# Moving sums of turned x, swapping products M1 and M3, and moving one tile's statistics in a fused attention and feed-forward layer

## What was changed

`x2_sum` gets another order (0 is now the form of Q4, 1 that of M3), and sum 0 runs in chunk 6 ahead of a q-v product, sums 1 and 2 ahead of `qv_product(14)`. Two buffers of x sums change places, so that sum 0 doesn't write where casts of x still lie. The slab sums of chunk 6 move behind `inverse(7, 0)`. From group 1 on M1 comes ahead of M3. Tile 11's statistics come right behind its addition, and tile 12's addition ahead of the first x sum.

```diff
-GRP_ORDER = ("M5", "N2", "M3", "M1", "Q4", "M7", "N6")
+GRP_ORDER = ("M5", "N2", "M1", "M3", "Q4", "M7", "N6")
+GRP_ORDER0 = ("M5", "N2", "M3", "M1", "Q4", "M7", "N6")
 def _grp_done(c, name):
-    return 7 * c + GRP_ORDER.index(name) + 1
+    return 7 * c + (GRP_ORDER if c else GRP_ORDER0).index(name) + 1
...
-    x2t = [... o_x1T + (8192, 12288, 0)[i] ...]
+    x2t = [... o_x1T + (0, 12288, 8192)[i] ...]
...
         def group(c):
-            e.wait_ge(s_x2, 1)
             e.wait_ge(s_g5, c + 1)
-            group_product(c, "M3")
-            e.wait_ge(s_x2, 3)
+            if c == 0:
+                e.wait_ge(s_x2, 2)
+                group_product(c, "M3")
+                e.wait_ge(s_x2, 3)
             e.wait_ge(s_w6, c + 1)
             e.wait_ge(s_gw, c + 1)
             group_product(c, "M1")
+            if c > 0:
+                group_product(c, "M3")
             group_product(c, "Q4")
...
         def x2_sum(i):
-            e.wait_ge(s_hev, 2 * NT)
+            e.wait_ge(s_hev, 2 * (12 if i == 0 else NT))
-            out, a, b = ((x2t[1], x2_block(0, 1), x2_block(1, 1)), (x2t[2], x2_block(1, 0), x2_block(0, 0)),
+            out, a, b = ((x2t[2], x2_block(1, 0), x2_block(0, 0)), (x2t[1], x2_block(0, 1), x2_block(1, 1)),
...
             for i in range(2):
                 if 3 <= c < 7:
                     cast(2 * c + 2 + i)
+                if c == 6 and i == 1:
+                    x2_sum(0)
                 qv_product(2 * c + i)
...
-        x2_sum(0)
-        for i in range(2):
-            slab_sum(6, i)
+        x2_sum(1)
+        x2_sum(2)
         qv_product(14)
         slab_difference(0)
-        x2_sum(1)
-        x2_sum(2)
         qv_product(15)
         group_pre(0)
         x2_sum(3)
         x2_sum(4)
         inverse(7, 0)
         slab_difference(1)
-        for i in range(2):
-            slab_sum(7, i)
+        for i in range(4):
+            slab_sum(6 + i // 2, i % 2)
         group_final(0, 0)
...
         y1_add(11)
+        stats(11, s_y1)
+        y1_add(12)
         x_sum(0, 0)
-        y1_add(12)
         x_sum(0, 1)
         x_sum(0, 2)
         y1_add(13)
         x_sum(0, 3)
         x_sum(0, 4)
         y1_add(14)
-        stats(11, s_y1)
         y1_add(15)
```

More of the change, by code:

```diff
@@ L45, in _wout_bank @@
     return (4 if t <= 7 else (0, 6, 2, 4, 6, 0, 2, 4)[t - 8]) + n
-GRP_ORDER = ("M5", "N2", "M3", "M1", "Q4", "M7", "N6")
+GRP_ORDER = ("M5", "N2", "M1", "M3", "Q4", "M7", "N6")
+GRP_ORDER0 = ("M5", "N2", "M3", "M1", "Q4", "M7", "N6")
 GRP_AB = (6, 2, 0)
 GRP_CD = (0, 6, 2)
-X2_ORDER = ("M3", "Q4", "M1", "M7", "N6")
+X2_ORDER = ("Q4", "M3", "M1", "M7", "N6")
 def _grp_done(c, name):
-    return 7 * c + GRP_ORDER.index(name) + 1
+    return 7 * c + (GRP_ORDER if c else GRP_ORDER0).index(name) + 1
 def _grp_bank(c, which):
@@ L157, in _build_nc @@
     pr = at16("t_p", o_t + 8192, 2 * 1024)
-    x2t = [at16(f"t_x2t{i}", o_x1T + (8192, 12288, 0)[i], 2048).rearrange("p (k t) -> p k t", t=TG) for i in range(3)]
+    x2t = [at16(f"t_x2t{i}", o_x1T + (0, 12288, 8192)[i], 2048).rearrange("p (k t) -> p k t", t=TG) for i in range(3)]
     w6 = [at16(f"t_w6{i}", o_x1T + 4096 + 1024 * i, 512) for i in range(2)]
```

## The computation

```python
# x: (2, 8192, 1024); 16 heads of 64; feed-forward width 3072, int8-valued weights
qkv = x @ W_qkv.T + b_qkv                  # q and v are used
cq, cv = haar(q, 3 levels), haar(v, 3 levels)   # along the sequence
prod = [cq[j] * weight_q[:, j] * cv[j] * weight_v[:, j] for j in range(3)] + [cq[3] * cv[3]]
x = layernorm(x + inverse_haar(prod) @ W_out.T + b_out)
gate, up = x @ (w_gate / 127).T, x @ (w_up / 127).T
x = layernorm(x + (silu(gate) * up) @ (w_down / 127).T)
```

## Where the time went without the edit

| | before |
|---|---|
| time, median of 3 | 633.87 us (633.71 to 634.6) |
| profiled execution's own time | 633.94 us |
| span in the profile, slowest core (all cores) | 632.4 us (629.8 to 632.4) |
| TensorE matmul busy | 612.3 us, 97% |
| VectorE busy | 501.5 us, 79% |
| ScalarE busy | 298.4 us, 47% |
| mean granted clock of TensorE, cores | 0.997 to 0.999 |

### Profiler output for the unedited kernel

The page is one execution under the profiler, slowest core; times in us unless marked ns, Lnnn a source line. Parts: engine busy times, 40 slices in busy tenths (PEclk is TensorE's granted clock), DMA queues, the critical chain, the costliest instruction groups (busy, mean ns, idle before and its releaser), DMA issues.

```text
span 632.4 us, 10506 instructions; the slowest of 8 cores (629.8 to 632.4 us)
## 1 busy us (share of the span) xinstructions
PE 612.3 (97%) x2916; PEld 283.2 (45%) x2973; DVE 501.5 (79%) x796; ACT 298.4 (47%) x632; POOL 86.7 (14%) x131
## 2 busy tenths in 40 slices
PE   6999999999999999999999999999999999999995
PEld 3655534444444444444444444444444444444443
DVE  2368787677977889889999997888887777899954
ACT  2535537666874554555553111255455555521212
POOL 2651000400001111011001101221100100011101
PEclk9999999999999999999999999999999999999999
DMA  8999994491512933113107031413321221001211
GB/s 186 223 236 232 157 157 81 107 160 68 101 33 113 366 133 122 67 67 132 69 1 134 0 135 51 149 67 135 122 78 68 97 103 68 1 1 45 89 68 66
DMA packets 35241, 67.82 MB, mean 107 GB/s; under 512 B 19184, under 2 KB 19184, under 8 KB 34672
## 3 DMA queue, kind: packets, MB, share of 16 engines
q0 software_dynamic: 13248, 46.14, 29.1%
q1 hardware_dynamic: 21648, 20.98, 11.2%
q10 hardware_dynamic: 288, 0.03, 0.0%
HBM read 45.12 MB, written 8.39 MB: 85 GB/s over the span
## 4 chain that ended last, share of the span: by engine, by line
PE 90%; DMA 4%; DVE 3%; issue 2%; SPq 0%; ACT 0%; DVEq 0%; POOL 0%; ACTq 0%; POOLq 0%
PE pb L642 45%; PE pb L649 21%; PE pb L544 8%; PE pb L509 7%; PE pb L479 6%; DMA t_xr<-xn 3%; PE pb L499 1%; PE pb L465 1%; DMA t_w<-wgu 1%; DVE t_x2t L1082 0%; SPq L323 0%; DVE t_xr L1307 0%; DVE t_bst L1123 0%; DVE t_w L1160 0%; DVE t_w L1156 0%
## 5 line engine op out<-in xcount | busy, mean ns | idle before, releaser
L642 PE MATMUL pb<-t_x1T,t_w 128*128 128x512 bf16 x750 | 172.9, 379 | 1.7 <-DVE t_w L1160 0.7
L642 PEld LDWEIGHTS pb<-t_x1T,t_w 128*128 128x128 bf16 x768 | 74.8, 98 | 92.1 <-issue 3.0
L649 PE MATMUL pb<-t_wd,t_h 128*128 128x512 bf16 x376 | 84.9, 379 | 0.4
L928 ACT ACTIVATE t_sg<-pb 128x512 f32<-128x512 f32 x96 | 57.1, 595 | 29.5 <-DVE pb L1288 29.5
L642 PE MATMUL pb<-t_tx,t_w 128*128 128x512 bf16 x283 | 65.5, 379 | 1.6 <-DVE pb L1281 1.1
L642 PE MATMUL pb<-t_x1n,t_w 128*128 128x512 bf16 x283 | 65.6, 379 | 0.3
L649 PE MATMUL pb<-t_tf,t_hs 128*128 128x512 bf16 (+1 forms) x296 | 64.9, 370 | 0.3
L649 PEld LDWEIGHTS pb<-t_wd,t_h 128*128 128x128 bf16 x384 | 37.5, 98 | 45.3
L544 PE MATMUL pb<-t_wo,t_mix 128*128 128x512 bf16 x251 | 56.3, 379 | 0.3
L380 POOL DMA_DIRECT2D t_w<-wgu x24 | 13.5, 561 | 266.7 <-PE pb L642 173.7
L479 PE MATMUL pb<-t_xh,t_slab 128*128 128x512 bf16 x201 | 45.3, 379 | 0.4
(11 more groups left out here) (120 smaller groups left out, 841.7 us busy)
## 6 DMA issues: line engine op xcount, KB each, us to landing
t_w<-wgu POOLq DMA_DIRECT2D x24, 768.0 KB, 4.0
t_xr<-xn SPq DMA_DIRECT2D x16, 512.0 KB, 14.4
t_xr<-bout POOLq DMA_DIRECT2D x16, 512.0 KB, 46.4
y<-t_yb SPq DMA_DIRECT2D x15, 512.0 KB, 2.7
t_w<-wgu POOLq DMA_DIRECT2D x24, 256.0 KB, 3.0
t_wd<-wd POOLq DMA_DIRECT2D x4, 1536.0 KB, 8.8
t_slab<-wq POOLq DMA_DIRECT2D x8, 256.0 KB, 14.0
t_slab<-wv POOLq DMA_DIRECT2D x8, 256.0 KB, 16.4
```

What stands on the lines that cost most here:

```text
L642: mm = e.matmul(pb[bank], w[:, 128 * kk:128 * (kk + 1)], x[:, kk, :], start=(opens and kk == 0), stop=(kk == 3), skip_group_check=True)
L649: mm = e.matmul(out, left[:, c], right[:, c], start=(opens and c == 0), stop=(c == NK - 1), skip_group_check=True)
L928: e.activation(out=sg[i], in_=pb[bank], func=AF.Silu, bias=0.0, scale=S_DEQ).then_inc(s_silu, 1)
```

## Measured

Run time stayed within half a per cent, up by 0.22%.

The changed kernel takes 635.37 us (median of 20; lowest 634.46), against 634.07 us for the kernel before (median of 20). The ratio is 1.0022, with a 95% interval of 1.0014 to 1.003: slower by about 1.4 us, where 1.7 us were forecast to be won.

A forecast was written before the change was run, and what follows sets the result against it. TensorE, busy 97% of the span, was taken as the bound, so only its gaps could be won: -0.5 us in the groups and -1.2 us at tile 11, -1.7 us, giving 632.2 us from 633.87, range 631.0 to 633.4.

The forecast's parts named there:

- Bound and first group: TensorE busy 97% of the span; in the first group M1's 1.27 us wait for its subtraction goes, 1.3 us won.
- Second group: Four slab sums ahead of its chain: chain ends at 93.7 at best, TensorE waits about 2.3 us, first group's gain lost.
- 0.6 us: Second group: its products were to end some 0.6 us later than before, after TensorE's wait of about 2.3 us.
- Groups 2 to 7: M1 with two products behind it hides the copy M7 waits for: 0.17 us each, 1.0 us in six.
- Tile 11: First gate product M1g: statistics and tile 12's addition move into VectorE's 3.50 us of waiting; whole 1.2 us gap goes.
- The sum: Whole kernel: 0.5 us won in the groups plus 1.2 us at tile 11, 1.7 us faster.
- The strongest way to slower: Group 1's chain slips another 1.5 us, later groups wait 0.3 us each for subtractions: about 635.3 us; chance of slower 0.04.

## Afterwards

### Why the prediction was wrong

**Main cause.** The change does win 3.4 us of gaps, and gives back 5 us, by two mechanisms. First, it also removes 14 waits from TensorE's program, which had always been met. That shortens its code, a 16 KB code fetch then falls into the 1 MB weight load that opens the second half, and the load takes 4.8 to 5.4 us instead of about 4.1, with TensorE waiting for it (1.4 to 1.9 us, before 0.5 to 0.8 and 1.4 on one core). With only these waits put back the changed kernel went from a ratio of 1.0022 to 0.9998; the kernel before with only these waits removed went to 1.0036 (637.02 us). Second, VectorE has four slab sums, two more than before, ahead of the chain of steps that the second group's product M1 needs. That chain ends 0.3 us later than before while TensorE arrives 1.2 us earlier and has no product M3 left to do meanwhile, so it waits 2.45 us, and on six of eight cores a stretch at half clock follows, 1.7 us more. With the slab sums moved behind the chain the second group fell from 13.80 us (or 12.11) to 9.50; with both mended the kernel took 630.81 us, ratio 0.9947.

**Bound and first group: right.** The prediction had TensorE as the bound and 1.3 us won in the first group, by sums that no longer delay the subtraction. It was 1.17 us (6.61 us for the group instead of 7.78).

**Second group: the mechanism right, two sizes wrong.** It said that the chain behind the slab sums stays where it was, that TensorE waits about 2.3 us, and that the products end 0.6 us late. The chain didn't quite stay: its last subtraction started at 93.34 us instead of 93.03. The wait was 2.45 us, the end 0.99 us late on the cores that kept their clock (a group 2.16 us longer, less the 1.17 us). The term of the sum that failed is this "0.6 us": it was 0.4 us short even at full clock, and it had no clock in it. TensorE stood still for 2.45 us in a stage that had been dense; on six cores its clock fell to 1.2 GHz, on the slowest one 1.0 us after it had started again, and the end was 2.7 us late there.

**Groups 2 to 7: right.** A gap of 0.17 us ahead of M7 in each was to go, 1.0 us; they became 1.05 us shorter. M1 ahead of M3 is a gain wherever the subtraction is in time; in the second group, where it isn't, the swap lengthens the stage by 0.7 us (12.11 us against 11.41 with M3 first).

**Tile 11: right.** 1.2 us was forecast. The first gate and up block became 1.14 to 1.25 us shorter, and this part alone took 633.4 us against 634.3, ratio 0.9981.

**The sum: wrong.** It was 0.5 us won in the groups and 1.2 us at tile 11. It took each stage for itself and all later stages as they were, and so had no term for the weight load at 401 us, over 200 us behind the last stage that it dealt with, which became about 1 us slower. Of the roughly 3 us between forecast and measurement, the ratio with and without the 14 waits gives them 1.5 us, of which about 1.1 us is seen in the stage that ends with the load (73.6 to 73.8 us with the waits, 74.4 to 75.0 without) and the rest isn't assigned; the half clock is 1.7 us on the cores that fell. The strongest way to slower that was named (later groups waiting for their subtractions) didn't occur.

**What was read and what was not.** The removed waits stood in the diff, and were passed over as free. That holds where they stand (groups 2 to 7 took 56.98 us with them and without) and not for where the code fetches land. The Trainium skill ("Runtime: NRT & Kernel Launch", Instruction fetch mechanics) says that the code of an engine is refilled in blocks of 16 KiB over a DMA queue, and that this is mostly hidden. The first agrees with the trace: queue 8 carries 25 packets, 0.41 MB, and its packet in question moves when TensorE's program alone changes. The second doesn't hold for a load that TensorE waits for: the two kernels compared with and without the 14 waits were 1.5 and 2.3 us slower without them.

**What stays open.** That the code packet slows the load because it occupies one of the 16 DMA engines that the load needs is argued and wasn't isolated; no run moved the packet without changing TensorE's program. Two things in the traces fit it: the load's tail, whose last packets come one behind the other over 1.1 us, and the lengths. The load less the packet's own duration is 3.8 to 4.2 us on 27 of the 32 cores that have the packet inside, as long as the load is without it, and 4.5 to 4.9 us on the other five. Nor is it shown why 14 instructions move the packet by 5 us (from 4.2 us ahead of the load to 0.5 us behind its start), or why a wait of the same length is followed by the half clock on some cores and not on others.

### What to carry to other kernels

Before a wait is called free, or taken out as redundant, look where the code fetches fall: the DMA view of the stretch of each load that an engine waits for has them as packets of the kind "instruction", and here 14 instructions more or fewer in TensorE's program moved one of them out or in. Where a new wait is put on TensorE on purpose or as a known cost, reckon it with the half clock behind it: here about 1.7 us more on part of the cores, behind waits of 2.0 to 2.6 us. Work that is needed late (these slab sums serve groups 6 and 7) belongs behind the chain that the next product waits for.

### What the runs showed of the hardware that was not expected

- A 16 KB code packet of 0.9 to 2.1 us inside a 1 MB weight load lengthens the load from about 4.1 us to 4.8 to 6.05 us. It did so on all 32 core records of the four kernels without the 14 waits; on the 32 of the four kernels with them the packet came ahead of the load, which took 3.95 to 4.26 us on 28, and 4.64 to 4.81 us on four, for a reason that isn't known.
- TensorE's clock fell to the lower level after waits of 2.4 to 2.5 us in the groups on 6 and on 4 of 8 cores, in two kernels. After the wait for that load it fell on 7 cores of three kernels, whose waits were 2.0 to 2.6 us; it did not on others with waits as long (2.1, 2.3, 2.5 and 2.6 us), and in these two places on none with a wait of 1.9 us or less. Each fall cost 1.5 to 2.1 us.
